# The end of a pipelined convolution block: three orders changed and two sums given to GpSimd

### Which function is being tuned?

```python
# block 0; gn is a group norm of 2 channels to a group
o = relu(bn1(conv3x3(sign(gn(x)),  sign(w1), groups=4)))   # 4 copies of 64 channels
o = bn2(conv3x3(sign(o), sign(w2), groups=4)) * lambdas
x = x + relu(sum_over_the_4_groups(o) + gn(x))             # called X1 below
# block 1
u     = gn(x) * m                                          # m: masks, resized to 28 x 28
att   = sigmoid(conv7x7([mean_c(u), max_c(u), m]))         # one plane of an image
out   = u * att
rn    = (out - mean_hw(out)) * rsqrt(var_hw(out) + eps) * gamma + beta
x     = x + relu(5 * rn)
```

### What does the change do?

- ScalarE: the copy of the last half of conv2's sums out of PSUM (`high_sums(15, 1)`) goes ahead of the relu of pair 14.
- TensorE: the second mix of pair 15 goes ahead of the first two turns of pair 13.
- VectorE: `low_sums(15, 1)` goes ahead of the statistics of pair 10, and `finish_block(15)` ahead of the maxima of pair 13. The statistics of pair 11 (`stats_o(11)`) go between the second and the third of the six last maxima.
- X1 of pair 14 is summed by GpSimd (`add_x(14)`, between the mask column of pair 13 and `scale3(10)`) instead of by VectorE.
- The last sum of pair 14 is made by GpSimd, as its last instruction, instead of by VectorE.
- GpSimd: `scale3(11)` goes ahead of the products with the attention of pairs 12 and 13.

```diff
--- before.py
+++ after.py
@@ -335,6 +335,8 @@
                     return
                 if t < POOL_SUMS:
                     sp.wait_ge(fin_added, t + 1)
+                elif t == NT - 2:
+                    sp.wait_ge(fin_added, POOL_SUMS + 1)
                 else:
                     sp.wait_ge(fin_last, t - POOL_SUMS + 1)
                 sp.dma_start(out_v[t], o[:, t, :]).then_inc(stored, 16)
@@ -373,7 +375,7 @@
             for t in range(NT - 6, NT - 1):
                 store_out(t)
             for h in range(2):
-                sp.wait_ge(fin_last, 4 + h)
+                sp.wait_ge(fin_last, 3 + h)
                 part_of = slice(HALF * h, HALF * (h + 1))
                 sp.dma_start(out_v[NT - 1, :, part_of], o[:, NT - 1, part_of]).then_inc(stored, 16)
             sp.wait_ge(stored, (NT + 1) * 16)
@@ -432,7 +434,7 @@
                     pool.tensor_tensor(o[:, t, :], o[:, t, :], att_b[:, t % 2, :], ALU.mult).then_inc(o_ready, 1)
 
             def add_x(t):
-                if has(t) and t < POOL_X:
+                if has(t) and t <= POOL_X:
                     pool.wait_ge(block_relu, t + 1)
                     pool.tensor_tensor(X[:, t, :], X[:, t, :], acc0[:, t % 2, :], ALU.add).then_inc(x1_ready, 1)
 
@@ -459,7 +461,7 @@
                     .then_inc(scale3_ready, 1)
 
             def last_sum(t):
-                if has(t) and t < POOL_SUMS:
+                if has(t) and (t < POOL_SUMS or t == POOL_X):
                     pool.wait_ge(fin_relu, t + 1)
                     pool.tensor_tensor(o[:, t, :], o[:, t, :], X[:, t, :], ALU.add).then_inc(fin_added, 1)
 
@@ -549,6 +551,7 @@
 
             make_u(NT - 3)
             mask_column(NT - 3)
+            add_x(NT - 2)
             scale3(NT - 6)
             attend(NT - 5)
             power2(NT - 2)
@@ -556,14 +559,15 @@
             mask_column(NT - 2)
             mask_column(NT - 1)
             last_sum(NT - 6)
+            scale3(NT - 5)
             attend(NT - 4)
             attend(NT - 3)
-            scale3(NT - 5)
             scale3(NT - 4)
             scale3(NT - 3)
             last_sum(NT - 5)
             scale3(NT - 2)
             scale3(NT - 1)
+            last_sum(NT - 2)
 
 
         @block.scalar
@@ -723,8 +727,8 @@
                 normalise2(k - 2)
                 sigmoid(k - 3)
 
+            high_sums(NT - 1, 1)
             relu_block(NT - 2)
-            high_sums(NT - 1, 1)
             last_relu(NT - 6)
             relu_block(NT - 1)
             sigmoid(NT - 3)
@@ -751,10 +755,10 @@
 
             def stats_x1(t):
                 if has(t):
-                    if t < POOL_X:
+                    if t <= POOL_X:
                         dve.wait_ge(x1_ready, t + 1)
                     else:
-                        dve.wait_ge(x1_last, t - POOL_X + 1)
+                        dve.wait_ge(x1_last, 1)
                     stats_of(t, 1, X[:, t, :])
 
             def stats_o(t):
@@ -941,12 +945,11 @@
                 low_sums(k, 0)
                 finish_block(k - 1)
 
+            low_sums(NT - 1, 1)
             stats_o(NT - 6)
-            add_last(NT - 2)
-            low_sums(NT - 1, 1)
+            finish_block(NT - 1)
             reduce_chunks(NT - 3, 0)
             reduce_chunks(NT - 3, 1)
-            finish_block(NT - 1)
             reduce_chunks(NT - 3, 2)
             stats_x1(NT - 2)
             add_last(NT - 1)
@@ -955,9 +958,10 @@
             u_of_last(NT - 2)
             terms2(NT - 1)
             u_of_last(NT - 1)
-            for t, n in LAST_TURNS:
+            for i, (t, n) in enumerate(LAST_TURNS):
+                if i == 2:
+                    stats_o(NT - 5)
                 reduce_chunks(t, n)
-            stats_o(NT - 5)
             stats_o(NT - 4)
             stats_o(NT - 3)
             attend_last(NT - 2)
@@ -965,7 +969,7 @@
             attend_last(NT - 1)
             stats_o(NT - 1)
             dve.wait_ge(rstd3, NT)
-            for t in range(NT - 4, NT - 1):
+            for t in range(NT - 4, NT - 2):
                 last_sum(t)
             last_sum_halves(NT - 1)
 
@@ -1194,9 +1198,9 @@
 
             conv2(NT - 1, 1)
             mix(NT - 1, 0)
+            mix(NT - 1, 1)
             turn(NT - 3, 0)
             turn(NT - 3, 1)
-            mix(NT - 1, 1)
             turn(NT - 3, 2)
             keep_clock(4, c2)
             attention(NT - 3)
```

### What does the profiler show before the change?

How to read it: one execution, slowest core, us unless ns; L and a number is a source line. 1 busy time by engine, 2 the same in 40 slices (tenths; PEclk the granted TensorE clock), 3 DMA queues, 4 the chain that set the end, 5 groups by cost and what they waited for, 6 DMA issues and landing times.

```text
span 223.2 us, 9000 instructions
## 1 busy us (share of the span) xinstructions
PE 198.0 (89%) x3807; PEld 123.5 (55%) x3807; DVE 152.3 (68%) x440; ACT 170.3 (76%) x230; POOL 154.0 (69%) x216
## 2 busy tenths in 40 slices
PE   8898997989899999899999898999999897698820
PEld 4456654455666476556665565566656564466810
DVE  2676465875756888568865882868465845988874
ACT  2785786989677988796999698988997889341392
POOL 8532273537152897789778979798969887937960
PEclk9999999999999999999999999999999999999955
DMA  7999003651309140654054305531271227224217
GB/s 206 302 298 326 28 7 106 205 147 42 109 10 254 36 147 7 204 159 146 4 174 122 140 10 147 149 93 58 91 206 57 93 88 208 59 89 145 75 72 288
DMA packets 12429, 28.48 MB, mean 128 GB/s; under 512 B 2293, under 2 KB 4213, under 8 KB 12389
## 3 DMA queue, kind: packets, MB, share of 16 engines
q1 hardware_dynamic: 11653, 26.84, 39.3%
q10 hardware_dynamic: 736, 1.06, 1.5%
HBM read 21.29 MB, written 6.61 MB: 125 GB/s over the span
## 4 chain that ended last, share of the span: by engine, by line
POOL 37%; PE 26%; DMA 11%; ACT 7%; DVE 6%; SPq 5%; issue 4%; ACTq 0%; POOLq 0%; DVEq 0%
DMA att_b<-attention_rows 10%; POOL o L419 9%; POOL o L432 9%; PE c L1013 7%; POOL X L437 6%; PE c L1034 6%; POOL o L464 5%; PE small L1079 3%; SPq L316 3%; PE small L1091 3%; ACT o L628 2%; DMA o<-in_scale 2%; PE y L1054 2%; POOL r L407 2%; POOL r L451 2%
## 5 line engine op out<-in xcount | busy, mean ns | idle before, releaser
L1034 PE MATMUL c<-S,w2t 64*32 64x392 f16 x2304 | 55.6, 331 | 5.4 <-DVE RD L802 4.1
L1013 PE MATMUL c<-E,w1t 64*128 64x420 f16 (+1 forms) x576 | 54.5, 330 | 0.9 <-ACT E L578 0.7
L1034 PEld LDWEIGHTS c<-S,w2t 64*32 64x32 f16 x2304 | 31.5, 92 | 24.9 <-issue 10.0
L802 DVE SCALAR_TENSOR_TENSOR RD<-RD,c 128x784 f16<-128x784 f16 x32 | 30.8, 961 | 20.5 <-ACT RD L606 20.5
L1013 PEld LDWEIGHTS c<-E,w1t 64*128 64x128 f16 x576 | 25.5, 94 | 25.1 <-issue 7.7
L743 DVE BATCH_NORM_STATS2 bnst<-X 128x6 f32<-128x392 f32 x64 | 32.7, 552 | 9.0 <-POOL X L437 6.1
L419 POOL TENSOR_TENSOR o<-o,mask_b 128x784 f32<-128x784 f32 x14 | 26.2, 1871 | 9.9 <-ACT o L628 9.9
L606 ACT ACTIVATE RD<-c 128x784 f16<-128x784 f32 x32 | 26.1, 815 | 8.0 <-PE c L1034 8.0
L594 ACT ACTIVATE S<-word,thr_high 128x840 f16<-128x840 int16 (+1 forms) x32 | 30.3, 947 | 0.2
L599 ACT ACTIVATE S<-word,thr_low_act 128x840 f16<-128x840 uint16 (+1 forms) x32 | 30.1, 940 | 0.0
L1079 PE MATMUL small<-cs,o 128*112 128x130 f32 x196 | 28.6, 286 | 1.6 <-POOL o L419 1.6
(11 more groups left out here) (135 smaller groups left out, 263.5 us busy)
## 6 DMA issues: line engine op xcount, KB each, us to landing
X<-in_x SPq DMA_DIRECT2D x16, 392.0 KB, 5.9
mask_b<-mask_rows SPq DMA_DIRECT2D x32, 196.0 KB, 3.4
out<-o SPq DMA_DIRECT2D x15, 392.0 KB, 4.0
att_b<-attention_rows SPq DMA_DIRECT2D x28, 196.0 KB, 4.9
o<-in_w ACTq DMA_DIRECT2D x1, 576.0 KB, 5.1
o<-in_masks SPq DMA_DIRECT2D x1, 512.0 KB, 8.3
band<-in_band SPq DMA_DIRECT2D x1, 441.0 KB, 9.7
cs<-in_cst SPq DMA_DIRECT2D x1, 434.0 KB, 6.1
```

The source lines that it names most:

```text
L802: dve.scalar_tensor_tensor(RD[:, hh, 1, :], RD[:, hh, 0, :], -IMG / TINY, second_sums(t, hh), ALU.mult, ALU.add).then_inc(low2, 1)
L1013: mm = pe.matmul(c1[:, 512 - n * (1 - i):512 + n * i], w1t[64 * i:64 * i + 64, s, :], window(START[i][hh], ROWS[hh], s, E[64 * i:64 * i + ...
L1034: mm = pe.matmul(second_bank(t, hh)[at:at + Q32, LOW + HALF * i:LOW + HALF * (i + 1)], w2t[64 * r:64 * r + 64, s, q, :], window(RH * half_ ...
```

### How fast was the old version?

| what | us |
|---|---|
| time, median of 3 runs (226.56 to 228.04) | 227.96 |
| the profiled execution: its own time | 225.08 |
| the profiled execution: span of the trace | 223.2 |
| busy in the span: PE / ACT / POOL / DVE | 198.0 / 170.3 / 154.0 / 152.3 |
| busy from 196 to 206 us (10 us): PE / DVE / POOL / ACT | 8.75 / 8.53 / 5.22 / 2.75 |
| busy from 206 to 216 us (10 us): POOL / DVE / PE / ACT | 8.81 / 8.57 / 6.33 / 5.94 |
| busy from 216 to 223 us (7 us): DVE / ACT / POOL / PE | 3.70 / 3.15 / 0.28 / 0 |

### Faster or slower?

The kernel now needs 0.98% more time.

The changed kernel takes 228.12 us (median of 20 executions, 226.34 to 229.43) against 226.12 us for the kernel before in the same runs (223.87 to 230.39). The ratio is 1.0098, 95% interval 1.0068 to 1.0127: about 2.2 us slower. The profiled executions took 225.08 us before and 228.13 us after, with spans of 223.2 and 226.2 us.

What follows compares the result with a forecast made beforehand. The prediction took a dependency chain in the drain, where no engine is full, to set the end. Its terms, +0.7 +0.4 -0.3 = +0.8 us, gave 228.8 us, range 227.0 to 230.2 us.

Steps and rivals of the forecast that it cites:

- within 1%: Whole kernel: slightly slower, time staying within 1% of the kernel before; chance 0.78.
- the terms that made the forecast slower: Drain chain to the attention: +0.7 us into statistics and u of pair 15, +0.4 us from pair 11's statistics.
- the term that was forecast as a gain: Last sums at the end: one VectorE sum fewer, 0.9 us, most lost beside GpSimd's sum; 0.3 us gained.
- The earlier cast and mix: Drain: with VectorE freed of pair 14's X1 sum (1.42 us), pair 15's block can finish over a microsecond sooner.
- ScalarE's relu of pair 10, held by GpSimd's new sum of X1: Drain: GpSimd's 1.86 us sum delays relu 10; block relu of pair 15 near 197.8, not 196.16; +0.7 us carried.
- Pair 11's statistics: Between the last maxima: 1.03 us plus 0.2 us aggregation fill a 0.80 us gap, adding 0.4 us before the attention.
- The tail gains 0.3 us: Last sums: one of VectorE's three goes, 0.9 us; GpSimd's sum beside the other two takes most back; 0.3 us gained.

### Why the prediction held the time and missed the tail

The main cause of the measured 1% is the last sum of pair 14 on GpSimd. It runs beside VectorE's last sums, both engines read two operands out of SBUF, and of two such instructions the later one waits for nearly all of the other. In the profiled execution the first of VectorE's last sums took 2.60 us instead of 0.97 us, and the four last stores, which fill the DMA engines for 4 us, began that much later. With this sum put back on VectorE and all else as changed, the kernel took 225.2 us, 0.9996 (0.9966 to 1.0027) of the kernel before. With the sum on GpSimd but VectorE's second operand taken from PSUM, the ratio was 0.9987 (0.9948 to 1.0025). With only this sum moved in the kernel before, it was 1.005 (1.0006 to 1.0094).

Which of VectorE's two sums waits makes no difference. In the profiles of the changed kernel with three more filler matmuls, and of the kernel before with only this sum moved, it was the second one. From the start of VectorE's last sums to the end of the span it took 8.5, 8.4 and 8.4 us in the three profiles with a wait, and 6.8 to 6.9 us in the four without.

The prediction forecast 228.8 us from 227.96 us, 0.4% slower; measured were 228.12 us against 226.12 us, ratio 1.0098. The direction, the range and "within 1%" held, the last barely. That 228.8 lies so near to 228.12 is luck: the kernel before, taken from three executions, was 1.8 us too high, and the loss over a microsecond too small. So is the direction: the terms that made the forecast slower came to 0.1 us where the convolution of the attention begins (206.82 us instead of 206.73 us), and to nothing clear of noise in the time of the kernel with the sum put back (0.9966 to 1.0027 of the kernel before). The loss came from the term that was forecast as a gain. The steps one by one:

- **The earlier cast and mix finish the block of pair 15 over a microsecond sooner.** Right: VectorE began it at 192.39 us instead of 195.11 us, 2.7 us sooner.
- **ScalarE's relu of pair 10, held by GpSimd's new sum of X1, holds the relu of pair 15 (+1.6 us there, +0.7 us on the chain).** The wait was the forecast one, but mis-sized. The relu of pair 15 began at 196.94 us instead of 196.16 us, 0.8 us later. The prediction added GpSimd's 1.86 us to a chain of the kernel before without asking what that chain's own rows were made of. GpSimd's small copy of the mask column took 0.96 us there, beside VectorE's sum of X1; with that sum moved away it took 0.21 us. VectorE also had slack, so the statistics of pair 15 began at 199.25 us instead of 199.41 us: nothing of the 0.7 us arrived.
- **Pair 11's statistics cost 0.4 us between the last maxima.** Right within 0.1 us: the 0.16 us lead at the statistics of pair 15 was a lag of 0.14 us at the third maximum, so 0.3 us.
- **The tail gains 0.3 us: one sum of 0.9 us fewer on VectorE, most of it lost to GpSimd beside it.** This is the step that failed, by size and sign: it cost 1.6 us. The prediction had the right row, a VectorE sum of 1.42 us beside a GpSimd product against 0.92 us alone, and read it as a slower rate. That sum began at 191.81 us, GpSimd's product ended at 192.40 us, and the sum ended 0.83 us after that, at 193.23 us: it had waited. Read so, the row says that a sum that begins with GpSimd's loses nearly all of 1.83 us. The two GpSimd rows of the kernel before, that product and the copy of the mask column, which in turn ended when VectorE's sum had:

```profile
190.54 1.86 POOL L419 TENSOR_TENSOR o<-o,mask_b 128x784 f32<-128x784 f32 x1
...
192.34 0.96 POOL L425 COPY red<-mT 112x14 f32<-112x14 f32 x1
```

The step also valued the wrong end. The removed third sum was worth nothing, because the stores were already running when it was done: with two sums on VectorE and no wait (its operand from PSUM) the end took 6.83 us from the first sum's start, with three sums in the kernel before 6.88 us. The kernel ended 5.8 to 5.9 us after the first store was issued in the five profiles where the next stores followed it at once, and 7.4 us after it in the two where they waited for VectorE's second sum.

A term that was not forecast stands in the pair of profiles but not in the times. The spread of the attention took 4.14 us before and 5.55 us after, because the granted clock fell from 1.00 to 0.50 (2.4 to 1.2 GHz) within it, near 212.4 us before and near 210.9 us after. The stretches of the changed kernel (busy us and instructions of PE, PEld, DVE, ACT and POOL, then granted TensorE clock, DMA share and GB/s):

```profile
209.00:210.50 1.50, 1.33 (x12) 1.36 (x13) 0.95 (x3) 1.47 (x5) 1.42 (x3) 1.00 0.00 0
210.50:211.00 0.50, 0.50 (x6) 0.50 (x6) 0.50 (x2) 0.36 (x2) 0.35 (x1) 0.92 0.00 0
211.00:214.75 3.75, 3.71 (x18) 3.44 (x17) 2.88 (x8) 3.37 (x8) 3.17 (x5) 0.50 0.00 0
```

TensorE had idled 0.43 us ahead of the spread and was busy when the clock fell. With the same order on TensorE the spread took 3.79 us in the kernel with the sum put back, and that kernel's time is the kernel before's, so this difference of one pair of profiles is no effect of the change that the times show. Filling the one gap that the change opens on TensorE (0.56 us) with three more filler matmuls left the time at a ratio of 1.0092. The mean granted clock was 0.9717 in the 35 executions of the kernel before that were timed beside four of the experiments, and 0.9683 in the 20 of the changed kernel. With the two levels that is 12.6 and 14.3 us at half rate (twice the missing share, times 223.4 and 226.2 us); the difference, 1.7 us, is no more than the longer tail. Whether the gap costs a few tenths stays open: in the kernel before, six fewer of the filler matmuls that only keep TensorE busy there gave 1.0039 (1.0004 to 1.0075), in whose trace the clock was down ahead of them already.

The trace's 1.6 us are 0.7% of the time. The measured loss is 1.0% with an interval from 0.68% to 1.27%, so 0.7% lies at its lower end; whether a further 0.3% was lost, and where, stays open.

### What carries over to other kernels?

Before an elementwise instruction is moved from VectorE to GpSimd, look at what VectorE will run at that moment: if VectorE reads two operands from SBUF and GpSimd reads SBUF too, the work is not done side by side but one after the other, and the later one waits for nearly all of the earlier (1.83 us for 128 x 784 float32 here). A duration that is longer beside another engine should be split into start, the other's end, and rest, to see whether it is a rate or a wait. And where a kernel ends in a queue of stores, ask when each store can be issued: a saving in a producer that is done while earlier stores still move is worth nothing (the third sum here), and a wait that leaves the queue empty costs, at the first store or at a later one (1.5 to 1.6 us here in both orders).

### What did the runs show of the hardware?

- The exclusion goes by who begins first and holds in both directions. VectorE's first sum took 2.60 us where GpSimd's began 0.07 us ahead of it, and GpSimd's took 2.54 us instead of 1.84 where VectorE's began 0.13 us ahead of it; with one of VectorE's operands in PSUM its sums took 0.97 us beside GpSimd's 1.85 us. The Trainium skill, "SBUF — State Buffer", section "Who interferes with whom", says that a VectorE instruction with two SBUF inputs contends with a GpSimd instruction that reads SBUF, and that issue order decides who blocks; these traces agree.
- Small GpSimd instructions are held up as well, also with a single operand: a copy of 112 x 14 took 0.96 us beside VectorE's sum of two SBUF operands and 0.21 us without one; a power of 128 x 1 took 1.27 us beside VectorE's u of pair 15 (X and mask, both in SBUF) and 0.55 us elsewhere in the same trace.
- TensorE's granted clock fell at different places of the same order of TensorE instructions: the spread took 5.55 us in the profile of the changed kernel and 3.79 us in those of the kernel with the sum put back and of the one with the PSUM operand, and 3.79 to 5.55 us over all seven profiles. In the run with six fillers fewer and in the one with the PSUM operand the clock was also down for some 3 us near 194 us, in the turns of pair 13 (0.50 to 0.55 in their stretches).
